# Inverse square roots of a four-layer attention kernel as powers of -0.5 on GpSimd

**Trace summary.** How to read it: one execution, slowest core, us unless ns; L and a number is a source line. 1 busy time by engine, 2 the same in 40 slices (tenths; PEclk the granted TensorE clock), 3 DMA queues, 4 the chain that set the end, 5 groups by cost and what they waited for, 6 DMA issues and landing times.

```text
span 2742.9 us, 46950 instructions
## 1 busy us (share of the span) xinstructions
PE 2218.7 (81%) x18459; PEld 1375.3 (50%) x18459; DVE 1626.4 (59%) x2485; ACT 1282.6 (47%) x2486; POOL 176.5 (6%) x67
## 2 busy tenths in 40 slices
PE   4799999558888974789898998989898998465588
PEld 2466667326566652445454544545454544343366
DVE  5666663546666646575758677584757586642331
ACT  2345545214555552465657474655646474211132
POOL 1101100010110000001010101010010101000000
PEclk6899999759999985789899998989899998666689
DMA  5544440063354301000000000000000000022200
GB/s 79 78 71 78 64 63 13 1 82 51 61 68 66 50 4 57 11 1 13 0 13 1 1 12 1 12 1 13 1 13 0 12 1 1 22 80 78 65 1 7
DMA packets 101695, 85.46 MB, mean 31 GB/s; under 512 B 43245, under 2 KB 96787, under 8 KB 101083
## 3 DMA queue, kind: packets, MB, share of 16 engines
q1 hardware_dynamic: 100602, 82.13, 17.6%
q10 hardware_dynamic: 864, 0.15, 0.1%
HBM read 42.52 MB, written 0.41 MB: 16 GB/s over the span
## 4 chain that ended last, share of the span: by engine, by line
PE 53%; DVE 25%; issue 7%; ACT 7%; DMA 5%; SPq 1%; DVEq 1%; ACTq 0%; POOL 0%; POOLq 0%
PE psum L560 49%; DVE arena L1920 5%; DMA ctxT<-in_ctxT 4%; DVE arena L1544 3%; DVE M L1883 3%; DVE n L1808 2%; ACT arena L1280 2%; DVE arena L1868 1%; ACT arena L1303 1%; DMA M<-arena 1%; PE psum L902 1%; ACT arena L1152 1%; ACT arena L1121 1%; ACT arena L1117 1%; DVE rk L1815 1%
## 5 line engine op out<-in xcount | busy, mean ns | idle before, releaser
L1152 ACT ACTIVATE arena<-psum 121x800 f32<-121x800 f32 (+2 forms) x400 | 334.8, 839 | 328.4 <-PE psum L560 324.6
L560 PE MATMUL psum<-arena,ctxk 121*128 121x400 f32 (+3 forms) x1024 | 349.4, 489 | 29.5 <-ACT arena L1297 24.9
L1280 ACT ACTIVATE arena<-psum,rk 121x100 f32<-121x100 f32 (+2 forms) x1248 | 306.7, 369 | 90.2 <-DVEq L1816 77.1
L560 PE MATMUL psum<-qeff,xkT 128*121 128x400 f32 (+2 forms) x832 | 301.4, 505 | 15.9 <-DVEq L1873 15.6
L1544 DVE TENSOR_REDUCE arena<-psum 100x1 f32<-100x722 f32 x256 | 222.4, 904 | 145.9 <-PE psum L560 145.7
L1539 DVE CUSTOM_DVE_ANT_0 arena<-psum,arena 100x722 bf16<-100x722 f32 x256 | 225.2, 907 | 141.1 <-PE psum L560 137.1
L560 PE MATMUL psum<-arena 121*9 121x100 f32 (+3 forms) x6928 | 282.3, 256 | 7.5 <-ACT arena L1360 4.8
L560 PEld LDWEIGHTS psum<-arena,ctxk 121*128 121x128 f32 (+2 forms) x1024 | 183.3, 201 | 159.1 <-issue 65.7
L560 PE MATMUL psum<-late,xkT 128*121 128x512 f32 (+2 forms) x452 | 233.0, 644 | 22.5 <-issue 20.4
L560 PEld LDWEIGHTS psum<-qeff,xkT 128*121 128x121 f32 (+2 forms) x832 | 146.9, 182 | 180.4 <-issue 117.3
L1920 DVE TENSOR_TENSOR arena<-arena,mB 121x1600 f32<-121x1600 f32 (+1 forms) x96 | 220.9, 2360 | 2.4
(11 more groups left out here) (419 smaller groups left out, 2905.8 us busy)
## 6 DMA issues: line engine op xcount, KB each, us to landing
ctxT<-in_ctxT SPq DMA_DIRECT2D x25, 722.0 KB, 4.9
arena<-arena SPq DMA_DIRECT2D x48, 181.5 KB, 6.0
late<-arena SPq DMA_DIRECT2D x48, 181.5 KB, 6.2
arena<-arena SPq DMA_DIRECT2D x48, 179.5 KB, 7.3
late<-arena SPq DMA_DIRECT2D x48, 179.5 KB, 7.4
ctxT<-in_ctx SPq DMA_DIRECT2D x9, 665.5 KB
ctxk<-in_ctx SPq DMA_DIRECT2D x8, 665.5 KB
arena<-in_e_W SPq DMA_DIRECT2D x2, 2048.0 KB, 10.3
```

The lines of the kernel that those rows point to most:

```text
L560: return pe.matmul(o, l, r, start=start, stop=stop, skip_group_check=True, **k)
L1152: act.activation(P3[0:r, d % PROBS, :].rearrange("p (a k) -> p a k", a=2), slot(s, r, GROUP), ACT.Exp).then_inc(ring.emptied["act"], 1)
L1280: i = act.activation(S_all[0:r, c, h * T:(h + 1) * T], bank(2 * s + k // 4, r, GROUP)[:, (k % 4) * T:(k % 4 + 1) * T], ACT.Copy, scale=rk[ ...
```

**Old kernel.**

| what | value |
|---|---|
| median of three runs | 2746.86 us |
| profiled execution, time | 2745.2 us |
| profiled execution, span | 2742.9 us |
| busy: TensorE matmul / VectorE / ScalarE / GpSimd | 81% / 59% / 47% / 6% |
| chain that ended last: TensorE / VectorE / ScalarE / issue | 53% / 25% / 7% / 7% |
| busy in 1428 to 1495 us, most of a score stage: TensorE / VectorE / ScalarE | 63.34 / 49.23 / 47.05 us, granted clock 0.97 |
| busy in 1495 to 1568 us, mostly an exponential stage: TensorE / VectorE / ScalarE | 62.00 / 49.74 / 36.88 us, granted clock 0.86 |

**Task.**

```python
def layernorm(x, g, b, eps=1e-05):
    m = jnp.mean(x, axis=-1, keepdims=True)
    v = jnp.mean((x - m) ** 2, axis=-1, keepdims=True)
    return (x - m) / jnp.sqrt(v + eps) * g + b
def rmsnorm(x, gamma, eps=1e-08):
    n = jnp.linalg.norm(x, axis=-1, keepdims=True) * x.shape[-1] ** (-0.5)
    return x / jnp.maximum(n, eps) * gamma
...
xn = layernorm(x, ln_x_g, ln_x_b)
...
qn = rmsnorm(q, qn_g) * scale
kn = rmsnorm(k, kn_g)
sim = jnp.einsum('bhid,bhjd->bhij', qn, kn)
```

**Change tried.** A tile `exponents` holds -0.5 and 0.5. GpSimd raises the variances and the mean squares to the power of -0.5 and writes the inverse deviation or inverse norm itself, so ScalarE's square roots and VectorE's reciprocals behind them go. The two norms of the expert block are raised to 0.5 there, and keep their reciprocals. In the score stage, VectorE and ScalarE both wait for GpSimd's result before they scale a chunk, and ScalarE's squares of a chunk wait until the sums of the chunk before are done.

```diff
+        exponents = sb("exponents", [128, 2, 16])
...
-            def take_roots(dst, src):
-                rooted[0] += 1
-                act.wait_ge(sem("variances_ready"), rooted[0])
-                act.activation(dst, src, ACT.Sqrt).then_inc(sem("deviations_ready"), 1)
...
-            def root_variances(b):
-                act.wait_ge(sem("a2_variances"), b + 2)
-                act.activation(stat[:, 6, 0:NCH], stat[:, 6, 0:NCH], ACT.Sqrt).then_inc(sem("a2_deviations"), 1)
...
-            def take_norms(b, r, c, at):
-                act.wait_ge(sem("a2_squares_summed"), event(b, c))
-                act.activation(n2[0:r, at, :], n2[0:r, at, :], ACT.Sqrt).then_inc(sem("a2_norms"), 1)
...
                     act.wait_ge(ring.full, ring.full_count(b, "norm", c))
+                    if c > 0:
+                        act.wait_ge(sem("a2_squares_summed"), event(b, c - 1))
...
-                    if c < NCH:
-                        take_norms(b, rows[c + 1], c + 1, (c + 1) % 2)
...
-                    if c == VARIANCE + 1:
-                        root_variances(b)
...
+            def invert_roots():
+                rooted[0] += 1
+                pool.wait_ge(sem("variances_ready"), rooted[0])
+                pool.tensor_tensor(stat[0:T, 4, 0:8], stat[0:T, 3, 0:8], exponents[0:T, 0, 0:8], ALU.pow
+                                   ).then_inc(sem("deviations_inverted"), 1)
+                pool.wait_ge(sem("deviations_inverted"), rooted[0])
...
+            def invert_deviations(b):
+                pool.wait_ge(sem("a2_variances"), b + 2)
+                pool.tensor_tensor(stat[:, 6, 0:NCH], stat[:, 6, 0:NCH], exponents[:, 0, 0:NCH], ALU.pow
+                                   ).then_inc(sem("a2_deviations_inverted"), 1)
+                pool.wait_ge(sem("a2_deviations_inverted"), b + 2)
+
+            def invert_norms(b, r, c, at):
+                pool.wait_ge(sem("a2_squares_summed"), 14 * b + c + 2)
+                pool.tensor_tensor(rk[0:r, at, :], n2[0:r, at, :], exponents[0:r, 0, :], ALU.pow
+                                   ).then_inc(sem("a2_norms_inverted"), 1)
+                pool.wait_ge(sem("a2_norms_inverted"), 14 * b + c + 2)
...
             with pool.Fori(0, B) as b:
-
+                rows = ROWS + [T]
+                for c in range(13):
+                    invert_norms(b, rows[c], c, c % 2)
+                invert_deviations(b)
                 gain_and_bias(b)
+                pool.wait_ge(sem("a2_keys_normalised"), b + 2)
+                invert_norms(b, T, 13, 0)
...
             def scale(b, step):
-                dve.wait_ge(sem("a2_deviations"), b + 2)
-                step(dve.reciprocal(s2, s2))
+                dve.wait_ge(sem("a2_deviations_inverted"), b + 2)
...
-            def invert_norms(b, r, c, at, step):
-
-                dve.wait_ge(sem("a2_norms"), event(b, c))
-                step(dve.reciprocal(rk[0:r, at, :], n2[0:r, at, :]))
-                dve.sem_inc(sem("a2_norms_inverted"), 1)
+            def inverted(b, c):
+
+                dve.wait_ge(sem("a2_norms_inverted"), event(b, c))
...
                     if c < NCH:
                         square_sums(c + 1)
 
+                    inverted(b, c)
...
-                    if c < NCH:
-                        invert_norms(b, rows[c + 1], c + 1, (c + 1) % 2, step)
```

More of the change, by code:

```diff
@@ L1068, in link @@
                 act.wait_ge(sem("act_step"), own[0])
-            rooted = [0]
-            def take_roots(dst, src):
-                rooted[0] += 1
-                act.wait_ge(sem("variances_ready"), rooted[0])
-                act.activation(dst, src, ACT.Sqrt).then_inc(sem("deviations_ready"), 1)
-            def root_of_rows():
-                take_roots(stat[0:T, 4, 0:8], stat[0:T, 3, 0:8])
             def turned(n):
-                root_of_rows()
                 n = n if n < 4 else n - 1
@@ L1191, in _ @@
                      ).then_inc(sem("slots_by_act"), 1)
-            root_variances(-1)
             act.wait_ge(sem("slots_by_dve"), STEP["gate_r_sum"])
@@ L1236, in carry @@
             def carry(b):
-                take_norms(b, T, 13, 0)
                 act.wait_ge(ring.full, ring.full_count(b, "turned", 0))
@@ L1267, in _ @@
                 square_keys(0)
-                take_norms(b, rows[0], 0, 0)
                 for c in range(13):
@@ L1347, in _ @@
             turned(7)
-            act.wait_ge(sem("experts_by_dve"), STEP["squares_ready"])
-            act.activation(stat[0:T, 5, 0:8], stat[0:T, 5, 0:8], ACT.Sqrt).then_inc(sem("norms_ready"), 1)
-            act.activation(small[0:E3, 40:41], small[0:E3, 40:41], ACT.Sqrt).then_inc(sem("norms_ready"), 1)
             def expert_hidden(e):
@@ L1382, in split_keys @@
                                    ).then_inc(sem(p + "keys_split"), 1)
+            rooted = [0]
+            def invert_roots():
[4 more added lines that the diff above has]
+                pool.wait_ge(sem("deviations_inverted"), rooted[0])
+            pool.memset(exponents[:, 0, :], -0.5).then_inc(sem("exponents_set"), 1)
+            pool.memset(exponents[:, 1, :], 0.5).then_inc(sem("exponents_set"), 1)
             pool.memset(Vo_w, 1.0).then_inc(sem("pool_set"), 1)
@@ L1389, in _ @@
             pool.wait_ge(sem("ones_placed"), 1)
+            pool.wait_ge(sem("exponents_set"), 2)
+            invert_roots()
             for layer in (0, 1):
@@ L1412, in gain_and_bias @@
                 pool.tensor_tensor(kk, kk, bc(W["lnxb"][:, :], ks, 1), ALU.add).then_inc(sem("a2_keys_normalised"), 1)
+            def invert_deviations(b):
[8 more added lines that the diff above has]
+                pool.wait_ge(sem("a2_norms_inverted"), 14 * b + c + 2)
+            invert_roots()
+            invert_deviations(-1)
             gain_and_bias(-1)
+            pool.wait_ge(sem("a2_keys_normalised"), 1)
+            invert_roots()
+            invert_roots()
+            invert_norms(-1, T, 13, 0)
             with pool.Fori(0, B) as b:
+                rows = ROWS + [T]
+                for c in range(13):
+                    invert_norms(b, rows[c], c, c % 2)
+                invert_deviations(b)
                 gain_and_bias(b)
+                pool.wait_ge(sem("a2_keys_normalised"), b + 2)
+                invert_norms(b, T, 13, 0)
+            for k in range(4):
+                invert_roots()
+            pool.wait_ge(sem("experts_by_dve"), STEP["squares_ready"])
+            pool.tensor_tensor(stat[0:T, 5, 0:8], stat[0:T, 5, 0:8], exponents[0:T, 1, 0:8], ALU.pow
+                               ).then_inc(sem("token_norms_ready"), 1)
+            pool.wait_ge(sem("token_norms_ready"), 1)
+            pool.tensor_tensor(small[0:E3, 40:41], small[0:E3, 40:41], exponents[0:E3, 1, 0:1], ALU.pow
+                               ).then_inc(sem("norms_ready"), 1)
         @block.vector
@@ L1430, in _, with invert_roots @@
             roots = [0]
-            def invert_roots(at):
+            def invert_roots():
+                roots[0] += 1
                 dve.sem_inc(sem("variances_ready"), 1)
-                roots[0] += 1
-                dve.wait_ge(sem("deviations_ready"), roots[0])
-                link(dve.reciprocal(at, at))
+                dve.wait_ge(sem("deviations_inverted"), roots[0])
             def norm_rows(dst, src, parts, n, width, scratch, st):
@@ L1447, in norm_rows @@
                 link(dve.tensor_scalar(st[:, 3, 0:n], st[:, 2, 0:n], 1.0 / width, LN_EPS, ALU.mult, ALU.add))
-                invert_roots(st[:, 4, 0:n])
+                invert_roots()
                 return dve.tensor_tensor(dst, dst, bc(st[:, 4, 0:n], shape, 2), ALU.mult)
@@ L1820, in normalise_queries @@
                 sum_squares(b, T, 13, 0, values2, step)
-                invert_norms(b, T, 13, 0, step)
+                inverted(b, 13)
                 step(dve.tensor_tensor(qn.rearrange("p (a h d) -> p a h d", a=2, d=DH),
@@ L1859, in _ @@
                 square_sums(0)
-                invert_norms(b, rows[0], 0, 0, step)
                 for c in range(13):
@@ L1971, in _ @@
             link(dve.tensor_scalar(stat[0:T, 3, 0:8], stat[0:T, 2, 0:8], 1.0 / F0, LN_EPS, ALU.mult, ALU.add))
-            invert_roots(stat[0:T, 4, 0:8])
+            invert_roots()
             for bb in range(B):
@@ L2067, in _ @@
             dve.sem_inc(sem("experts_by_dve"), 1)
-            dve.wait_ge(sem("norms_ready"), 2)
+            dve.wait_ge(sem("norms_ready"), 1)
             link(dve.tensor_scalar(stat[0:T, 5, 0:8], stat[0:T, 5, 0:8], eps, None, ALU.add))
@@ L2168 @@
 QUERY_PART = (0, 1, 2, 0, 1, 0)
-STEPS = [9, 16, 81, 12]
+STEPS = [9, 16, 66, 12]
 def w3a_off():
```

**Effect.** Change in run time: -0.43%.

The changed kernel takes 2738.48 us in the median of seven runs (2733.98 to 2740.84), against 2749.7 us for the kernel before on the same chips. The ratio is 0.9957 (95% interval 0.9947 to 0.9966): some 11 us faster, where 37 us had been forecast.

A forecast was written before the change was run, and what follows sets the result against it. The prediction took VectorE's steps to pace the score stage, with TensorE close behind. Gains of 25 us there and 12 us in the exponential stage took 2746.9 us to near 2710 us, range 2676 to 2750.

The forecast's parts named there:

- The main cause of the gain: Score stage, third cross-attention: 0.47 us leaves VectorE's pacing steps; about 0.35 us for 9 of 13 chunks, 8 laps, 25 us.
- giving back part of the 0.47 us: Score stage: TensorE is close behind VectorE, busy 63.34 of 67 us, so only about 0.35 us a chunk is counted.
- what a power costs: GpSimd: a power of 16 elements, at ten times the simple pace per element, under 1 us, with some 3 us slack.
- the norms outside the loop: Ten layer norms outside the loop trade two short instructions for one; counted as zero.
- The exponential stage: VectorE's 1.5 us wait for the variances' root, two table loads and a reciprocal go; 1.5 us a lap counted, 12 us.
- The chunks that were counted as unmoved: Score stage: the first three or so chunks of a lap look bound by TensorE, so only some 9 of 13 gain.
- Behind chunk 12: The wait for the query's root, up to 1.6 us, shrinks while TensorE still works through the last chunk; nothing counted.
- The way to the slower side: Score stage: a power over 5 us makes GpSimd the pace; 7 us adds 210 us, some 2950 us; slower: 0.16.

**Why the prediction was wrong.**

The change gained about 11 us, from 2749.7 to 2738.48 us, where 37 us had been forecast. The direction and the main mechanism held; three terms of the sum did not. The main cause of the shortfall is the length of a power on GpSimd, 2.90 us where the forecast had taken under 1 us: with every power of the changed kernel replaced by a product of two constants, and the order and all waits kept, it took 2708.3 us, 30 us less.

**The main cause of the gain was forecast rightly.** In the score stage of the third cross-attention VectorE's own row of steps sets the pace, and taking the reciprocal and its wait out of it shortens a chunk, from 5.07 to 4.68 us where nothing else holds it. The forecast took the 0.47 us of that reciprocal and its wait off VectorE's row and counted 0.35 us of it for 9 of 13 chunks, 25 us in all. Ten chunks of a lap fell together from 49.85 to 46.98 us, 2.87 us a lap and 23 us over eight laps. With the reciprocal alone left out of the kernel before, the same ten chunks fell to 47.57 us, and the kernel by 19 us in the median. The forecast's reason for giving back part of the 0.47 us also held: TensorE follows close behind. With one of VectorE's two maxima left out of the changed kernel as well, the ten chunks fell by no more than 1.0 us, with TensorE busy 45.89 of 46 us.

**The step that failed most: what a power costs, and that the norms outside the loop were counted as zero.** The forecast put a power of 16 elements under 1 us, from the pace for each element of GpSimd's products and copies with a factor of ten, and let "two short instructions for one" cancel out. A power takes 0.38 us and 158 ns for every element of a partition: 2.90 us for 16, 1.64 us for 8. The long product's pace is 2.2 ns for each element (1536 in 3434 ns), so the factor is some 70. Where a norm stands alone, nothing hides this. From the variance to its use it was 0.57 us with root and reciprocal (0.74 us at one norm), and is 1.81 to 1.89 us with the power. Nine such norms pay about 1.27 us each, the first query norm 2.4 us (from 0.74 to 3.14 us) and the two expert norms 2.1 us (a wait of 0.42 us became 2.49), some 16 us; only the very first norm gained, 4 us. With these norms put back to ScalarE and VectorE, all but the first, the kernel took 2723.86 us, 14.6 us less than the changed one, with the laps as they were. So the powers are what cost these stretches their time.

The Trainium skill's page "GPSIMD Engine Reference", section 3.1 (Elementwise), gives about 2.6 cycles an element for a two-input operation, and a measured addition of 2048 elements in 4497 ns, 2.2 ns an element. The product of 1536 elements in 3434 ns (also 2.2 ns) agrees in the kernel before. A power's 158 ns is some 70 times that, so such a rate says nothing about it.

**The exponential stage: the wait was seen rightly, but it was not on the path.** VectorE waited 1.5 us a lap there for ScalarE's root, with a table load of 1.28 us ahead of it and another behind. The forecast counted 1.5 us of some 2 us a lap, 12 us. From the first subtraction of that stage to the next lap it gained 0.53 us, about 4 us in all. With that root alone turned into a copy in the kernel before, loads and wait vanished, and the time fell by 4 to 5 us (2749.83 to 2744.65 us by the medians). Behind that point TensorE was busy 38.53 of 39 us, so what arrives earlier waits for it. The forecast's own table showed TensorE at 62 of 73 us over the whole stage, but the profile should have been read by stretches: the idle part lies at the beginning (busy 11.16 of the first 18 us and 3.88 of the next 7), not where the wait was.

The Trainium skill's page "ScalarE: Activation LUTs", section "What ACT_TABLE_LOAD costs", gives 1283 ns for a load, as the trace does, and a drain of 1380 ns besides. The trace shows no such drain as a separate time here: the exponential before the load starts at 1529.92 us and takes 1.63, and the load starts at 1531.56 us.

**The chunks that were counted as unmoved got slower.** The first three or so chunks of a lap had been written off as bound by TensorE, at no cost. From chunk 0 to chunk 2 it takes 0.80 us more a lap, 6 us in all. No other chunk's work covers the power there, nor in chunk 12. With products in place of the powers 0.7 us of this came back. Behind chunk 12 the change itself cost nothing (12.77 and 12.63 us), but there the products gained 1.0 us more, which the power's length had hidden. With the lone norms put back and the power of the first and the last chunk in two halves of 8 columns, so that the first heads' scale is there after 1.64 us, the lap took 1.1 us less than with the lone norms put back alone. From the start of a lap to chunk 0 it takes 0.32 us more; with the products this was 0.11 us, with the halves 0.47. Single laps differ by 0.7 us in that stretch of the kernel before, and its mean granted clock is 0.68 to 0.85 in laps 2 to 8 before and 0.70 to 0.85 after, so that part of it ran at 1.2 GHz in both. What the 0.32 us come from was not settled.

That the kernel with products took just about the forecast 2710 us is in part luck: the 1.1 us a lap that it gains behind chunk 12 over the kernel before, counted as nothing in the forecast, stand in for what the exponential stage did not give.

**The way to the slower side was real, only not reached.** It had been said that a power over 5 us would make GpSimd the pace of the score stage, and that 7 us would mean some 2950 us. With two powers in a row it did: 6.89 us a chunk and 2951.09 us.

In sum, by the two profiled executions: the loop gained 19.7 us where 37 us were forecast, and the stretches around it gave back 10.5 us where none was.

**What to carry to other kernels.**

Price a function on an engine by its own rate, and not by a simple operation's: where no row has it, one short run with a few sizes gives the fixed part and the part for each element. Put a slow instruction on an idle engine only where other work covers its whole length (here ten chunks of thirteen), and leave the lone ones, with nothing to do in between, on the fast pair of square root and reciprocal: the version that does so, with the first and the last power of a lap in halves, took 2713.75 us against 2738.48. And before a vanished wait is counted as gain, look at which engine is full right behind it.

**What the runs showed of the hardware.**

**The price of a power.** A power on GpSimd costs the same for each element however many partitions are in use: 1, 8, 12 and 16 elements a partition took 539, 1641, 2269 and 2902 ns on 8, 100, 128 and 100 to 121 partitions, and lie on one line. Half a power, 8 elements, took 1.64 us on 121 partitions too.

**GpSimd and VectorE can hold each other up.** GpSimd's multiplication by the gain, 1536 elements, took 3434 ns in the mean before and 4891 ns after, and 4887 ns with products in place of the powers, so the powers are not what slows it. Which of the two engines begins first decides. In the kernel before, the multiplication begins 0.01 us ahead of VectorE's subtractions and takes 3.43 us, and each of VectorE's two takes some 5.1 us in place of 1.8. In the kernel after, VectorE begins 0.05 us ahead: its first subtraction takes 1.82 us and the two others 5.07 each, and the multiplication takes 1.6 us longer. The timelines, before and then after (start us, us, engine, line, operation, out<-in, count, idle before):

```profile
1535.26 3.43 POOL L1410 TENSOR_TENSOR ctxT<-ctxT,w_lnxg 128x1536 f32<-128x1536 f32 x1 [142.84 <-DVEq L1689]
1535.27 10.09 DVE L1920 TENSOR_TENSOR arena<-arena,mB 121x1600 f32<-121x1600 f32 x2
```

```profile
1532.88 11.81 DVE L1934 TENSOR_TENSOR arena<-arena,mB 121x1600 f32<-121x1600 f32 x3
1532.93 5.07 POOL L1397 TENSOR_TENSOR ctxT<-ctxT,w_lnxg 128x1536 f32<-128x1536 f32 x1 [3.23 <-DVEq L1707]
```

The second of two powers in a row shows the same. It took 3.75 us in place of 2.90 where VectorE had 0.99 us of a maximum left when it began, 3.33 us where 0.57 us of an addition were left, and 2.90 us in the first pair of a lap, where VectorE was in neither. VectorE's sums, and its scaling of scores out of PSUM, did not stretch a power. VectorE is hardly held up by one: its subtraction that begins 0.01 us behind a power takes 1.88 us in place of 1.81. All this is read from the traces, and no run was made to test it.

In the changed kernel no power of a chunk was stretched so, and the longer multiplication lies off the path, since the stretch that holds it is full of TensorE's work (40.00 of 40 us).
